# The first chunk's keys are dealt from ScalarE's queue, and ScalarE makes two of the three parts of the row maxima

### What is the reference?

```python
# x: (2, 2048, 256); 16 heads of width 16
q, k, v = (split_heads(layernorm(x) @ W.T + b) for W, b in ((Wq, bq), (Wk, bk), (Wv, bv)))
q, k = rope(q), rope(k)
att = einsum('bhqd,bhkd->bhqk', q, k) / 4
att = softmax(where(causal, att, -inf))
x = x + einsum('bhqk,bhkd->bhqd', att, v).transpose(0, 2, 1, 3).reshape(b, t, 256) @ Wo.T + bo
h = layernorm(x)                                   # fp4: blocks of 16, scale = max|block| / 6
x = x + fp4_linear(silu(fp4_linear(h, w_gate)) * fp4_linear(h, w_up), w_down)   # 256 -> 704 -> 256
```

### What does the change do?

It has four parts. The key deals of the four units of the first chunk are issued by ScalarE, where before SyncE issued them in turn with the query deals. In every unit the two casts to bf16 that make the high and the middle part of the maxima are ScalarE activations and no longer VectorE copies, with a semaphore of their own, while the reduction, the two subtractions and the transpose stay on VectorE. The rehearsal prices the masked pieces of the first pass higher. Its lead for that pass goes from 200 to 800 ns. The last two act on the whole order of instructions.

```diff
-SOONER_NS = dict(a=0, w=-20000, xn=10000, s=200, st=0, pv=-1000, place=10000, norm=200, c=(0, -2000), tile=1000)
+SOONER_NS = dict(a=0, w=-20000, xn=10000, s=800, st=0, pv=-1000, place=10000, norm=200, c=(0, -2000), tile=1000)
...
+            if k == 0:
+                plan.start(rehearse_first_keys(u, free), SOONER_NS["place"])
+                continue
             for n, (_, terms) in enumerate(RUNS):
                 yield from plan.load("sp", ("deal k", u, n), 64 * terms, free)
+
+    def rehearse_first_keys(u, free):
+
+        for n, (_, terms) in enumerate(RUNS):
+            yield from plan.load("act", ("deal k", u, n), 64 * terms, free)
...
-            yield from plan.through(("s1", n), 0.428 * keys, "dve", 66 * len(parts) + 1.04 * keys, [],
+            ns = 114 * len(parts) + 1.045 * keys if own else 66 * len(parts) + 1.04 * keys
+            yield from plan.through(("s1", n), 0.428 * keys, "dve", ns, [],
...
-            yield from plan.step("dve", (f"neg{n}", u), 90 if n < 5 else 160, [(f"neg{n - 1}", u)] + (old if n == 5 else []),
-                                 shares=n < 5)
+            engine, ns = ("act", 200) if n in (1, 3) else ("dve", 90 if n < 5 else 160)
+            yield from plan.step(engine, (f"neg{n}", u), ns, [(f"neg{n - 1}", u)] + (old if n == 5 else []), shares=n in (2, 4))
...
+            def round_maxima(u):
+
+                yield when["neg1", u]
+                at.wait_ge(max_vector[u % 2], MAX_STEPS * (u // 2) + 1)
+                act.activation(max_parts[:, u % 2, 0, :, 0], neg_max[:, u % 2], ACT.Copy).then_inc(max_scalar[u % 2], 1)
+                yield when["neg3", u]
+                at.wait_ge(max_vector[u % 2], MAX_STEPS * (u // 2) + 2)
+                act.activation(max_parts[:, u % 2, 0, :, 1], neg_rest[:, u % 2], ACT.Copy).then_inc(max_scalar[u % 2], 1)
...
-                yield when["neg1", u]
-                at.wait_ge(done, first + 1)
-                dve.tensor_copy(high, whole).then_inc(done, 1)
...
-                yield when["neg3", u]
-                at.wait_ge(done, first + 3)
-                dve.tensor_copy(middle, rest).then_inc(done, 1)
...
+                    *(deal_keys(act, at, u) for u in range(len(units)) if units[u][0] == 0),
```

More of the change, by code:

```diff
@@ L669, in preln_layer @@
         TILE_VECTOR, TILE_POOL, TILE_SCALAR = 15, 9, 2
-        MAX_STEPS = 6
+        MAX_STEPS, MAX_ROUNDINGS = 4, 2
         w_set = [n % 2 for n in range(len(ffn_weights))]
@@ L718, in preln_layer @@
         max_vector = [sem(f"max{s}_vector") for s in range(2)]
+        max_scalar = [sem(f"max{s}_scalar") for s in range(2)]
         project_moments = [sem(f"project{s}_moments") for s in range(len(A))]
@@ L771, in place_maxima, with spare_set_over, chunk_is_stored, deal_keys @@
                                  max_rows[p % 2:P:2, u % 2, p // 2, :]).then_inc(max_placed[u % 2], 16)
+        def spare_set_over(at, c):
+            for s, home in A_SPARE.items():
+                if home == c and s in a_final:
+                    at.wait_ge(parts_stored[s], 16 * len(STORES) * a_turns[s])
+        def chunk_is_stored(at, k):
+            for z in range(k * PAIRS_PER_CHUNK, (k + 1) * PAIRS_PER_CHUNK):
+                at.wait_ge(parts_stored[a_set[z]], 16 * len(STORES) * (a_turn[z] + 1))
+        def deal_keys(engine, at, u):
+            k, g = units[u]
+            c = k % NCHUNKS
+            here = slice(g * GROUP * CHUNK, (g + 1) * GROUP * CHUNK)
+            for n, (first, terms) in enumerate(RUNS):
+                yield when["deal k", u, n]
+                chunk_is_stored(at, k)
+                if k >= NCHUNKS:
+                    at.wait_ge(*filled("st", GROUP * final_step[(NCHUNKS - 1) * NGROUPS + g] + 3))
+                else:
+                    spare_set_over(at, c)
+                src = parts_dram[k, 1, 0:terms].rearrange("s a (d h) t -> (s a d) (h t)", h=HEADS)[:, here]
+                engine.dma_start(k_mem[first * HD:(first + terms) * HD, c, g, :], src).then_inc(k_dealt[g], 16)
         def sync_engine(sp):
@@ L792, in constants @@
                 sp.dma_start(out_bias[:, :], bo.partition_broadcast(P)).then_inc(bo_loaded, 16)
[L794 to L798, removed]
             def key_ones(c):
                 yield when["key ones", c]
-                spare_set_over(c)
+                spare_set_over(at, c)
                 sp.dma_start(k_mem[TERM_ROWS:ROWS, c, :, :].rearrange("p g n -> p (g n)").bitcast(F32),
@@ L836, in store_parts @@
                     sp.dma_start(dst[:, blocks], A[s]["stored"][:, blocks]).then_inc(parts_stored[s], 16)
-            def chunk_is_stored(k):
-                for z in range(k * PAIRS_PER_CHUNK, (k + 1) * PAIRS_PER_CHUNK):
-                    at.wait_ge(parts_stored[a_set[z]], 16 * len(STORES) * (a_turn[z] + 1))
             def deal(u):
                 k, g = units[u]
-                c = k % NCHUNKS
                 here = slice(g * GROUP * CHUNK, (g + 1) * GROUP * CHUNK)
@@ L847, in deal @@
                     yield when["deal q", u, n]
-                    chunk_is_stored(k)
+                    chunk_is_stored(at, k)
                     if u >= Q_SLOTS:
@@ L854, in deal @@
                                  src).then_inc(q_dealt[u % Q_SLOTS], 16)
[L855 to L863, removed]
+                if k:
+                    yield from deal_keys(sp, at, u)
             def pack_output(u):
@@ L1315, in scalar_engine @@
                     load(("v bias load",), v_bias[:, :], bv.partition_broadcast(P), v_bias_loaded),
-                    biases(), constants(), probabilities(), outputs(), *(attention_weight(s) for s in range(len(attention_weights))),
+                    biases(), constants(), probabilities(), outputs(),
+                    *(round_maxima(u) for u in range(len(units))), *(attention_weight(s) for s in range(len(attention_weights))),
                     *(ffn_weight(n) for n in range(len(ffn_weights))), *(project(z) for z in range(len(pairs))),
@@ L1378, in place_maxima @@
                 done, first = max_vector[u % 2], MAX_STEPS * (u // 2)
+                rounded, before = max_scalar[u % 2], MAX_ROUNDINGS * (u // 2)
                 high, middle, low = (max_parts[:, u % 2, p // 2, :, p % 2] for p in range(SPLIT))
@@ L1383, in place_maxima @@
                 dve.tensor_reduce(whole, piece_max[:, u % 2, :, 0:c + 1], AX.X, ALU.max, negate=True).then_inc(done, 1)
-                yield when["neg1", u]
-                at.wait_ge(done, first + 1)
-                dve.tensor_copy(high, whole).then_inc(done, 1)
                 yield when["neg2", u]
-                at.wait_ge(done, first + 2)
+                at.wait_ge(rounded, before + 1)
                 dve.tensor_tensor(rest, whole, high, ALU.subtract).then_inc(done, 1)
-                yield when["neg3", u]
-                at.wait_ge(done, first + 3)
-                dve.tensor_copy(middle, rest).then_inc(done, 1)
                 yield when["neg4", u]
-                at.wait_ge(done, first + 4)
+                at.wait_ge(rounded, before + 2)
                 dve.tensor_tensor(low, rest, middle, ALU.subtract).then_inc(done, 1)
                 yield when["neg5", u]
-                at.wait_ge(done, first + 5)
+                at.wait_ge(done, first + 3)
                 at.wait_ge(ones_made, 3)
```

### What did one profiled run look like?

How to read it: one execution, slowest core, us unless ns; L and a number is a source line. 1 busy time by engine, 2 the same in 40 slices (tenths; PEclk the granted TensorE clock), 3 DMA queues, 4 the chain that set the end, 5 groups by cost and what they waited for, 6 DMA issues and landing times.

```text
span 1278.0 us, 40057 instructions
## 1 busy us (share of the span) xinstructions
PE 1202.1 (94%) x16718; PEld 676.2 (53%) x16718; DVE 1101.2 (86%) x2932; ACT 755.0 (59%) x1630; POOL 473.6 (37%) x501
## 2 busy tenths in 40 slices
PE   7678899999999999999999999999999999999876
PEld 6445454554555555455665655545554456454554
DVE  5799898999889989985688999899998998963875
ACT  4356577777555856766565565466754766666311
POOL 2945454562322121204455562312223011232664
PEclk9879899999999999999999999999999999999988
DMA  4745234322121010120334222210111000000000
GB/s 108 176 104 149 71 85 131 86 59 60 29 60 44 20 52 3 35 69 11 88 107 126 77 68 61 53 47 8 52 52 52 19 2 19 2 11 17 22 17 12
DMA packets 79504, 72.40 MB, mean 57 GB/s; under 512 B 25934, under 2 KB 65744, under 8 KB 79312
## 3 DMA queue, kind: packets, MB, share of 16 engines
q1 hardware_dynamic: 76296, 68.76, 20.2%
q10 hardware_dynamic: 3028, 1.09, 0.4%
HBM read 45.07 MB, written 24.35 MB: 54 GB/s over the span
## 4 chain that ended last, share of the span: by engine, by line
PE 59%; DVE 26%; ACT 4%; DMA 4%; POOL 3%; issue 2%; SPq 1%; ACTq 1%; DVEq 0%; POOLq 0%
PE bank L993 11%; PE bank L969 10%; PE bank L1005 10%; PE bank L948 10%; DVE piece_max L1372 10%; DVE bank L1369 8%; PE bank L1124 6%; PE bank L1064 4%; ACT prob L1258 3%; PE bank L1072 2%; PE bank L1115 2%; DMA inverse_sums<-inverse_dram 2%; DVE piece_max L1369 1%; PE bank L1098 1%; DVE c_mem L1459 1%
## 5 line engine op out<-in xcount | busy, mean ns | idle before, releaser
L1258 ACT ACTIVATE prob<-bank 128x512 f32<-128x512 f32 (+3 forms) x1280 | 593.4, 544 | 269.1 <-PE bank L969 142.7
L1372 DVE TENSOR_REDUCE piece_max<-bank 128x1 f32<-128x512 f32 x768 | 488.5, 678 | 11.7 <-PE bank L948 10.7
L969 PE MATMUL bank<-q_mem,k_mem 99*32 99x512 bf16 (+11 forms) x5120 | 385.8, 344 | 11.9 <-DMA q_mem<-max_rows 6.2
L948 PE MATMUL bank<-k_mem,q_mem 96*32 96x512 bf16 (+14 forms) x5120 | 382.5, 345 | 14.2 <-DVE piece_max L1369 6.9
L993 PE MATMUL bank<-prob,V 128*32 128x512 f32 (+3 forms) x2560 | 296.0, 535 | 7.2 <-ACT prob L1258 5.2
L948 PEld LDWEIGHTS bank<-k_mem,q_mem 96*32 96x32 bf16 x5120 | 137.0, 97 | 190.4 <-issue 110.6
L1597 POOL TENSOR_TENSOR c_mem<-c_mem 128x256 f32<-128x256 f32 (+1 forms) x72 | 82.9, 1153 | 400.1 <-DVE c_mem L1471 400.0
L969 PEld LDWEIGHTS bank<-q_mem,k_mem 99*32 99x32 bf16 x5120 | 147.7, 97 | 155.8 <-issue 63.5
L1369 DVE CUSTOM_DVE_ANT_0 bank<-bank,past_keys 128x32 f32<-128x32 f32 (+15 forms) x512 | 208.3, 471 | 1.9 <-PE bank L948 1.7
L993 PEld LDWEIGHTS bank<-prob,V 128*32 128x32 f32 x2560 | 72.2, 110 | 57.3 <-ACT prob L1258 22.1
L974 PE MATMUL bank<-mask_kq,ident_h 128*32 128x96 bf16 (+3 forms) x2048 | 102.4, 201 | 0.0
(11 more groups left out here) (177 smaller groups left out, 1335.5 us busy)
## 6 DMA issues: line engine op xcount, KB each, us to landing
output_dram<-attn SPq DMA_DIRECT2D x28, 256.0 KB, 3.1
parts_dram<-a_mem SPq DMA_DIRECT2D x13, 512.0 KB, 3.9
q_mem<-parts_dram SPq DMA_DIRECT2D x32, 192.0 KB, 3.1
k_mem<-parts_dram SPq DMA_DIRECT2D x32, 192.0 KB, 3.6
q_mem<-parts_dram SPq DMA_DIRECT2D x32, 128.0 KB, 3.2
k_mem<-parts_dram SPq DMA_DIRECT2D x32, 128.0 KB, 3.6
c_mem<-in_L_attn_x SPq DMA_DIRECT2D x29, 128.0 KB, 2.1
out<-c_mem SPq DMA_DIRECT2D x29, 128.0 KB, 1.7
```

Source lines behind the costliest of these rows:

```text
L948: m = pe.matmul(b[COLUMNS * h:COLUMNS * (h + 1), of], q_rows(u)[0:TERM_ROWS, h, block * COLUMNS:(block + 1) * COLUMNS], k_rows(k0 // CHUNK ...
L969: mm = pe.matmul(b[k0:k0 + COLUMNS, since:CHUNK], k_rows(j // TPC, g)[:, h, first:first + COLUMNS], q_rows(u)[:, h, since:CHUNK], start=Tr ...
L1258: act.activation(prob[:, n % NP, off:CHUNK], bank_of("st", n)[:, off:CHUNK], ACT.Exp, scale=SCALE).then_inc(drained("st", n)[0], 1)
L1372: r = dve.tensor_reduce(most, scores, AX.X, ALU.max)
```

### How fast was the old version?

| | |
|---|---|
| time, median of 3 runs (lowest to highest) | 1284.27 us (1283.06 to 1288.6) |
| profiled execution: time, span | 1279.82 us, 1278.0 us |
| mean granted TensorE clock, share of full speed | 0.975 |
| busy: TensorE (PE), VectorE (DVE), ScalarE (ACT), GpSimd (POOL) | 1202.1 us (94%), 1101.2 us (86%), 755.0 us (59%), 473.6 us (37%) |
| the chain of work that ended last | PE 59%, DVE 26%, ACT 4%, DMA 4%, POOL 3%, issue 2% |

### Faster or slower?

Run time went down by 1.6%.

| | before | changed |
|---|---|---|
| median of the runs (lowest to highest) | 1286.43 us (1283.06 to 1289.38, 4 runs) | 1264.24 us (1263.5 to 1265.15, 4 runs) |
| ratio, with its 95% interval | | 0.9836 [0.9807, 0.9864] |
| profiled execution: time, span | 1279.82, 1278.0 us | 1265.15, 1263.4 us |
| TensorE busy; idle (span less busy); mean granted clock | 1202.1; 75.9 us; 0.975 | 1194.3; 69.1 us; 0.983 |
| VectorE, ScalarE busy | 1101.2, 755.0 us | 1069.6, 757.9 us |

A forecast was written before the change was run, and what follows sets the result against it. At attention's start it took the path from stored chunk over deals and first maxima to the second pass as the bound, in the steady part TensorE. Terms of 1.3, 1.5 and 2 us, about 5, took 1284.3 to 1279 us, range 1269 to 1290.

The forecast's parts named there:

- the sum of about 5 us: Whole kernel: all counted gains together, taking 1284.3 us to 1279 us, range 1269 to 1290.
- the steady part: Attention where TensorE is the limit (e.g. 400 to 600 us): 64 casts, at least 11 us, leave VectorE; counted 2 us.
- the new order: Whole kernel: longer lead and new prices reshuffle the order of everything; a spread of several us, no sure sign.
- Deals from a second queue: Start of attention: first unit's keys arrive about one issue turn sooner, 1.3 us; nothing counted for later units.
- The first unit's maxima: Start of attention: casts leave VectorE's in-order queue, where TensorE stood 2.91 us for placed maxima; counted 1.5 us.
- The slower case: Each of 64 casts: in-order ScalarE waits for VectorE, delaying exponentials and TensorE; 0.15 us each, 10 us more, 1294 us.

### Why was the prediction wrong?

The forecast was 1279 us, within 1269 to 1290; measured were 1264.2 us. The direction was right, and the size was four times too small.

The main cause of the measured outcome is two things that bring much only together. One is that the two casts of each unit's maxima no longer stand on VectorE, where they took up to 1.5 us beside GpSimd's work and all that was behind them waited. The other is the order of instructions that this plan, with a lead of 800 ns and the new prices, happens to give. The order alone, on the old engines, took 1277.0 us (ratio 0.9969 [0.9930, 1.0008], with one high time of 1293.97 us in it); the new engines alone, in the old order, 1281.5 us (0.9973); the order with only the casts moved 1267.7 us (0.9855); all of it 1264.2 us (0.9836). Alone they give 8 and 3 us by the medians, together 22. What the gain consists of is in the profiles: from the kernel before to the changed one TensorE's idle time fell by 6.8 us, and its work at half clock from 47.6 to 26.9 us, worth 10.4 us; other busy time grew by 2.5 us.

For the engines alone the sum of about 5 us was near: in the old order they brought 3 us. What failed is the step from there to the whole change, the steady part at 2 us and the new order as a mere spread.

Step by step:

- Deals from a second queue, counted at 1.3 us since the first unit's keys arrive sooner. They were issued 3.24 us sooner (40.08 us in place of 43.32) and landed sooner, the last at 46.8 us in place of 49.5. But the first unit's queries, issued at the same time from the other queue, took 6.0 to 7.2 us to land where they had taken 3.8 to 4.6, so keys and queries were there at 49.3 us in place of 49.5. The first scores began at 51.51 us where it had been 51.79: TensorE was at the projections until then. With the deals back on SyncE's queue the kernel took 1267.7 us, with an interval that overlaps that of the changed one. The term is not visible.
- The first unit's maxima, counted at 1.5 us since the casts leave VectorE's queue. From the reduction to the placing they took 2.81 us in place of 7.86, and the second pass began at 70.83 us and not at 73.55, 2.7 us sooner. But 0.7 us of this was there when the first query deal was issued. Counted from that issue the second pass came after 31.6 us before and 29.6 us now, after 31.1 us with the new order on the old engines, and after 30.9 us with the new engines in the old order. So the engines brought 0.8 us in the old order and 1.4 us in the new one. This term came out near.
- The steady part, counted at 2 us. This term failed. I priced the 64 casts by their medians, 11 us of VectorE's time. By their means, 320 and 347 ns, they took 21.3 us, since 14 of them lasted over 0.4 us, the longest 1.5 us, and these hold up an in-order queue. The mean alone would not have mended the forecast, since in the old order the same move brought 3 us in all. In the order of the changed kernel with the casts on VectorE, one cast of 1.58 us is part of a chain of 6.64 us that leaves TensorE idle for 3.08 us; with the casts on ScalarE, none of which takes over 0.283 us in the changed kernel, that chain is 3.49 us. The larger part of that difference, 1.95 us, is another VectorE instruction that no longer meets one of GpSimd's. I also took the steady part's idle time (3 us in 200) for all that was to be won there, and of idle time the 2 us were right: between 80 and 1190 us TensorE idles 28.1 us in place of 29.9. Not counted was what a gap costs in clock. Before, three gaps of 2.2 to 3.3 us near 130, 682 and 987 us stood in stretches of 20 us with a granted clock of 0.75, 0.91 and 0.83, a mix of 2.4 and 1.2 GHz. After, those three stretches have 1.00. Between 80 and 1190 us TensorE worked 5.7 us at half clock in place of 21.9, worth 8.1 us, four times the term. In the new order, moving the casts off VectorE took 5.6 to 7.6 us of idle time and 17 us of work at half clock, worth 8.5 us, out of this stretch, by profiled executions of which that with the casts on VectorE is a high one (1281.98 us, median 1277.0).
- The new order, "a spread of several us and no sure sign". This is the step that let the time out of the range. That there is no sure sign held: the lead and the prices alone, put into the kernel before, made it 1.05% slower (1299.6 us). The size did not: with the new engines, five orders took 1264.2 us (as changed), 1278.8 (old prices in the plan), 1281.5 (the whole old plan), 1282.9 (lead of 200 ns) and 1284.3 us (lead of 600 ns). The range should have been as wide as that, and that the changed kernel fell at its fast end is luck as far as these runs show.
- The slower case, ScalarE standing before each cast with the exponentials behind it: ScalarE did wait 9.7 us in all for the reductions and 6.4 us for the subtractions, but in ten waits each, and TensorE's idle time fell.

The Trainium skill ("SBUF — State Buffer", "Who interferes with whom") has it that VectorE's casts can take, in some modes, a port pair shared with GpSimd, which one of them holds for its whole instruction, that a subtraction with both inputs in SBUF contends as well, and that ScalarE never waits on anyone. The traces agree: in the kernel before none of the 45 casts that began with no GpSimd instruction running took over 0.18 us, while 14 of the 19 others took over 0.4 us and ended 0.036 to 0.040 us after a GpSimd instruction did; the subtractions left on VectorE still reach 1.3 us in the changed kernel, and the 64 casts on ScalarE lie between 0.206 and 0.283 us there.

The tail deserves a word, since it looks like a cause. In the changed kernel attention ends later, with its last sums copied at 1203.5 us and not at 1191.2, and after it four feed-forward tiles remain to be stored and not seven, so that the rest takes 59.9 us and not 86.8. But the same order on the old engines has that same short tail, 61.5 us, and took 1277.0 us. Tiles moved ahead of attention's end cost there what they save behind it.

What stays open is why this order is better than its four neighbours, the kernels with the same engines and another order. Its TensorE idle time is the lowest of the five (69.1 us, against 76.4 to 81.7), with one gap over 1.5 us between 80 and 1200 us. That it has fewer gaps is shown. The clock is not all of it either: with the old prices TensorE worked 28.7 us at half clock, nearly as little, and the kernel took 1278.8 us. That the lead or the prices bring this about by what they mean is not, and the times with leads of 200, 600 and 800 ns, 1282.9, 1284.3 and 1264.2 us, speak against it.

### What carries over to other kernels?

Where one of two engines that disturb each other has a chain of tiny steps on the critical path, look at the longest of them and not at the median, and count what stands behind it in the queue: moving the casts brought 3 us in one order (with the deals) and 9 us in another (1277.0 to 1267.7 us). Where a scheduler fixes the order, a change of any price or lead is a draw of a new order. Separate it from the change proper by running the new order on the old work and the old order on the new work, and try a neighbouring value before crediting the number. A gap of TensorE can be worth more than its length, where the clock falls around it: look at the busy time at half clock beside the idle time.

### What did the runs show of the hardware?

- One gap of 5.34 us before 232.80 us, in the changed kernel, is in a stretch of 20 us with a granted clock of 0.83, while 1.00 holds on both sides; a stretch with 18.27 of 20 us busy kept 1.00, and another with 17.54 us busy and one gap of 2.19 us did not (0.91). A stretch of the kernel before with 17.70 us busy and one gap of 2.00 us kept 1.00. The Trainium skill ("TensorE: Matmul & The Clock Gate", "Part 1: The HAM clock gate (the 'warmup' mystery)") says that the throttled state is the default and activity releases it, which fits these rows.
- The same cast of 128x16 took from 0.140 to 1.506 us on VectorE (kernel before) and from 0.206 to 0.283 us on ScalarE (changed kernel), though its median is longer there (0.223 against 0.175 us). On VectorE each of the 14 casts over 0.4 us began while a GpSimd instruction ran and ended 0.036 to 0.040 us after one ended.
- With keys and queries dealt from two queues at once, the first three query deals took 6.0, 6.3 and 7.2 us from issue to landing; from one queue in turn they took 3.8, 3.9 and 4.6 us.
- An order of the same instructions moves this kernel by 20 us (1264.2 to 1284.3 us on the same engines), more than either cause that can be named.
